# Attention softmax pipeline: squares turned at the head of the even step, placing in a loop, value products at the end of the odd step, one step sooner

### What does this kernel compute?

```python
def _attention(x, ctx, wq, wk, wv, wo, bo):
    B, N, _ = x.shape                       # 128, 64, 160
    M = ctx.shape[1]                        # 64
    q = (x @ wq).reshape(B, N, HEADS, DHEAD).transpose(0, 2, 1, 3)   # 20 heads of 64
    k = (ctx @ wk).reshape(B, M, HEADS, DHEAD).transpose(0, 2, 1, 3)
    v = (ctx @ wv).reshape(B, M, HEADS, DHEAD).transpose(0, 2, 1, 3)
    sim = jnp.einsum('bhid,bhjd->bhij', q, k) * SCALE
    attn = jax.nn.softmax(sim, axis=-1)
    out = jnp.einsum('bhij,bhjd->bhid', attn, v)
    out = out.transpose(0, 2, 1, 3).reshape(B, N, INNER)             # 1280 wide
    return out @ wo + bo

x = first_cross_attention(x, ctx_2048)      # 20 heads of 8, other weights
n = _layer_norm(x, ln1_g, ln1_b)
x = x + _attention(n, n, a1_wq, a1_wk, a1_wv, a1_wo, a1_bo)
n = _layer_norm(x, ln2_g, ln2_b)
x = x + _attention(n, context, a2_wq, a2_wk, a2_wv, a2_wo, a2_bo)
x = _geglu_ff(_layer_norm(x, ln3_g, ln3_b), ff_w1, ff_b1, ff_w2, ff_b2) + x
```

### What was edited?

On VectorE the turning of quad x - 2 moves from behind the maximum and the shift of quad x - 1 to ahead of them, and it now waits until the value products of the quad before are through; that wait leaves the SyncE program. SyncE's program is put in the same loop over groups as those of the other engines. On TensorE the value products of quad x - 2 stand at the end of the odd unit of step x; before, those of quad x - 3 stood in the even unit of step x (which is the next step for the same quad), behind the scores and the keys, or at x = 0 behind the queries. On ScalarE the two copies of the value products' results stand at the head of the even unit, ahead of the queries' copy; before, they stood behind the keys' copy. No arithmetic is changed.

```diff
@@ -279,6 +279,7 @@   def square(self, dve, g, w):
         dve.wait_ge(self.normed, n + 1)
         if real(before(g, w, 1)[0]):
             dve.wait_ge(self.landed, PLACING * n)
+            dve.wait_ge(self.valued, n)
         dve.transpose(self.squares(w).rearrange("p h n i -> p n h i"),
                       self.e[w % 3][:].rearrange("p r q (h j) -> p (r q) h j", h=2)).then_inc(self.squared, 1)
@@ -286,8 +287,6 @@   def place(self, sp, g, w):
         n = g * QUADS + w
         sp.wait_ge(self.squared, n + 1)
-        if real(before(g, w, 1)[0]):
-            sp.wait_ge(self.valued, n)
         for b in range(2):
@@ -583,8 +582,7 @@   SyncE
-            for g in range(last + 1):
-                body(g, min(g // GROUPS, 1), g - min(g // GROUPS, 1) * GROUPS, g < last, g > 0)
+            over_stages(sp, body)
@@ -655,16 +653,16 @@   ScalarE
+                    if not late and three:
+                        output(*before(g, x, 3), 0)
+                        if x != 3:
+                            output(*before(g, x, 3), 1)
                     if front:
                         queries_in(g, s)
                     if s == 7 and front:
                         output(g, 0, 1)
                     if front:
                         keys_in(g, s)
-                    if not late and three:
-                        output(*before(g, x, 3), 0)
-                        if x != 3:
-                            output(*before(g, x, 3), 1)
                     if front:
                         values_in(g, s)
@@ -691,11 +689,11 @@   VectorE
+                    if not late and two:
+                        sm.square(dve, *before(g, x, 2))
                     if not late and one:
                         sm.maximum(dve, *before(g, x, 1))
                         sm.shift(dve, *before(g, x, 1))
-                    if not late and two:
-                        sm.square(dve, *before(g, x, 2))
                     if late and one:
@@ -837,7 +835,7 @@   TensorE
-                    one, three = (front if x >= n else tail for n in (1, 3))
+                    one, two = (front if x >= n else tail for n in (1, 2))
@@ -854,16 +852,14 @@
                     if s == 0 and front:
                         project_queries(g, s)
-                    if s == 0 and tail:
-                        times_values(*before(g, x, 3))
                     if front:
                         project_keys(g, s)
-                    if s in (2, 4, 6, 8) and three:
-                        times_values(*before(g, x, 3))
                     if s == 5 and tail:
                         project_out(g - 1, 1)
                     if front:
                         project_values(g, s)
+                    if late and two:
+                        times_values(*before(g, x, 2))
```

### What did one profiled run look like?

The page is one execution under the profiler, slowest core; times in us unless marked ns, Lnnn a source line. Parts: engine busy times, 40 slices in busy tenths (PEclk is TensorE's granted clock), DMA queues, the critical chain, the costliest instruction groups (busy, mean ns, idle before and its releaser), DMA issues. The chain is left out here.

```text
span 2733.5 us, 89300 instructions
## 1 busy us (share of the span) xinstructions
PE 2584.9 (95%) x37888; PEld 2140.2 (78%) x37888; DVE 1584.7 (58%) x2449; ACT 1313.7 (48%) x2318; POOL 824.5 (30%) x584
## 2 busy tenths in 40 slices
PE   7989999899999999999999999999999999979999
PEld 5667777677787777877777888888888888867887
DVE  6887878665555555455556555454555555535554
ACT  6666666454445454445544444444444444422222
POOL 3433344323223222222222222223222222214443
PEclk9999999999999999999999999999999999989999
DMA  2222121332222222222233222222222222212221
GB/s 72 72 69 67 46 69 39 89 85 66 64 58 70 64 68 64 57 64 70 72 79 104 65 68 65 62 65 77 64 69 62 71 76 68 59 45 64 58 58 53
DMA packets 194350, 181.84 MB, mean 67 GB/s; under 512 B 25568, under 2 KB 153056, under 8 KB 194016
## 3 DMA queue, kind: packets, MB, share of 16 engines
q1 hardware_dynamic: 185376, 166.94, 23.6%
q10 hardware_dynamic: 8640, 9.70, 1.3%
HBM read 71.69 MB, written 20.97 MB: 34 GB/s over the span
## 5 line engine op out<-in xcount | busy, mean ns | idle before, releaser
L269 POOL TENSOR_TENSOR att_sm_e<-att_sm_e,att_sm_inverse 128x1024 f32<-128x1024 f32 x160 | 305.6, 1910 | 1406.9 <-DVE att_sm_inverse L260 1406.9
L623 ACT ACTIVATE att_keys<-att_sm_proj 128x512 f32<-128x512 f32 x320 | 191.8, 599 | 526.3 <-PE att_sm_proj L748 526.3
L814 PEld LDWEIGHTS att_sm_y<-att_wo,att_outs 128*128 128x128 f32 x2560 | 362.7, 191 | 19.8 <-issue 9.3
L814 PE MATMUL att_sm_y<-att_wo,att_outs 128*128 128x160 f32 x2560 | 371.9, 301 | 5.5 <-DVE ln_xo L474 4.8
L236 DVE TENSOR_REDUCE att_sm_top<-att_sm_scores 128x16 f32<-128x1024 f32 x160 | 195.6, 1222 | 248.5 <-PE att_sm_scores L783 248.0
L253 DVE TENSOR_REDUCE att_sm_total<-att_sm_e 128x16 f32<-128x1024 f32 x160 | 195.0, 1219 | 241.0 <-ACT att_sm_e L264 240.9
L631 ACT ACTIVATE att_values<-att_sm_proj 128x512 f32<-128x512 f32 x320 | 192.7, 602 | 223.3 <-PE att_sm_proj L767 222.6
L802 PEld LDWEIGHTS att_sm_out<-att_sm_placed,att_values 64*64 64x64 f32 x10240 | 169.2, 138 | 131.1 <-DMA att_sm_placed<-att_sm_e 89.2
L802 PE MATMUL att_sm_out<-att_sm_placed,att_values 64*64 64x64 f32 x10240 | 191.7, 225 | 72.4 <-DMA att_sm_placed<-att_sm_e 72.3
L644 ACT ACTIVATE att_outs<-att_sm_out 128x512 f32<-128x512 f32 x320 | 177.2, 597 | 170.9 <-PE att_sm_out L802 121.8
L616 ACT ACTIVATE att_queries<-att_sm_proj 128x512 f32<-128x512 f32 x320 | 190.3, 595 | 94.8 <-PE att_sm_proj L728 94.7
(11 more groups left out here) (175 smaller groups left out, 5536.3 us busy)
## 6 DMA issues: line engine op xcount, KB each, us to landing
att_sm_placed<-att_sm_e SPq DMA_DIRECT2D x1280, 64.0 KB, 2.0
x<-ln_xo SPq DMA_DIRECT2D x48, 320.0 KB, 2.7
ln_x<-x SPq DMA_DIRECT2D x48, 320.0 KB, 3.4
ln_xr<-x SPq DMA_DIRECT2D x48, 320.0 KB, 3.3
ip_c_x<-in_ctx SPq DMA_DIRECT2D x16, 512.0 KB, 5.0
att_c_x<-in_ctx SPq DMA_DIRECT2D x16, 512.0 KB, 5.2
ip_x<-in_x SPq DMA_DIRECT2D x16, 320.0 KB, 5.6
ln_xr<-in_x SPq DMA_DIRECT2D x16, 320.0 KB, 3.7
```

What stands on the lines that cost most here:

```text
L269: pool.tensor_tensor(e, e, self.inverse[:].rearrange("p r q -> p (r q)").unsqueeze(2).broadcast_to([P, 16, 64]), ALU.mult).then_inc(self.n ...
L623: act.activation(keys[s % RING][:], sm.proj[1][:], ACT.Copy).then_inc(k_in, 1)
L814: end = pe.matmul(sm.y[:, 0:DIM], outs[:, 2 * w + z, block], wo_sb[:, u, :], start=u == 0, stop=u == UNITS - 1)
```

### What were the times without the change?

| what | value |
| --- | --- |
| time, median of 3 runs (lowest to highest) | 2736.02 us (2733.59 to 2743.88) |
| profiled execution: time, span | 2735.43 us, 2733.5 us |
| PE busy | 2584.9 us (95%) |
| DVE, ACT, POOL busy | 1584.7 (58%), 1313.7 (48%), 824.5 us (30%) |
| self attention, 527 to 1400 us: PE busy, granted clock | 814.41 of 873.00 us, 0.98 |
| cross attention, 1420 to 2445 us: PE busy, granted clock | 1004.59 of 1025.00 us, 0.99 |
| value products (L802) on PE: all idle time before them that the placing DMAs ended | 72.3 us |
| one `square` (L282), one normalising (L269), one exponential (L264) | 1.234, 1.910, 1.054 us |
| one placing DMA (8 a quad): issue to landing | 2.0 us |

### Faster or slower?

Slower: a run takes 1.2% more time than it did.

The changed kernel took 2769.47 us (median of 4 runs, 2766.28 to 2776.00) against 2736.87 us (median of 4 runs), a ratio of 1.0119 with a 95% interval of 1.0092 to 1.0146: 1.2% slower. The profiled execution took 2768.69 us, its span 2766.8 us.

The account below looks back on a forecast made before the run. TensorE was taken to bound the kernel. 19 us more waiting in the self attention and 16 against 17.5 us in the cross attention gave some 18 us more, shaded to 14: 2750 us, range 2700 to 2783.

Parts of the forecast that it names:

- The gain is capped near 70 us.: TensorE's waits for placed squares, 53.1 us in self and 17.5 in cross attention, cap the gain, plus some clock.
- The ring.: Short self steps: value products 1.16, turning 1.23, placing 6.4 us make about 8.9 us with semaphores, no shorter than 8.78.
- The normalising on GpSimd: Short self steps: the turning may also wait for the normalising, which ends at 969.40, behind the start of the step.
- The head of a group.: First step of a self group: the turning stands behind the layer norm's parts, so TensorE waits about 2.4 us.
- The self attention's sum.: Self attention, 16 groups: 4.5 us of waiting a group against 3.3 before, so 19 us more.
- The cross attention's sum: Cross attention: about 1 us of new waiting at each group head, 16 us, against 17.5 us that may go.
- The shade of 4 us for the copies ahead of the exponential.: Whole kernel: 18 us more shaded to 14, since copies ahead of the exponential go away and may bring it forward.
- unshaded sum of 18: Self and cross attention together: some 18 us more of TensorE's waiting, before shading to 14.
- If SyncE's loop issues the DMAs more quickly: Self attention: with exponential and normalising a full microsecond earlier, most waits vanish, about 2685 us; faster by over 0.5%: 0.25.

### Why was the prediction right?

The prediction was 2750 us, slower; the kernel got slower, by 33 us instead of 14. It rested on two sums of TensorE's waits for the placed squares: 19 us more in the self attention, which came out near the measured 17.8 us but partly by luck, and a gain of 1.5 us in the cross attention, where the profile got 15.0 us longer. Main cause: the value products moved up in TensorE's program by more than the turned squares (the probabilities of a quad, 4 heads, turned on VectorE and set in place by eight DMAs) move up in time, so TensorE waits for the placing DMAs. Its idle time there went from 72.3 to 111.3 us, with its busy time unchanged (2584.9 and 2584.0 us). Each half was run by itself. The earlier turning alone took 2683.4 us, against 2733.4 of the kernel before on the same chip; adding the products' new place with what belongs to it (the copies ahead of the queries', the wait on VectorE, the loop) brought that to 2769 to 2770 us, 86 us more. The products' new place without the earlier turning took 3307 us, in a single run.

**"The gain is capped near 70 us."** This was the waiting for the placing that there was to win. Right, and the earlier turning alone took 50 us of it, with 23.2 us of waiting left. The change as a whole threw this gain away.

**The ring.** In a short step each quad's products, turning and placing wait for one another in a circle, which sets the shortest step. Said: products 1.16, turning 1.23, placing 6.4 us, about 8.9 us with the semaphores, no shorter than the 8.78 us of before. The timeline of the changed kernel in the self attention shows it:

```profile
853.96 1.22 DVE L253 TENSOR_REDUCE att_sm_total<-att_sm_e 128x16 f32<-128x1024 f32 x1 [1.12 <-ACT att_sm_e L264]
...
855.55 1.90 POOL L269 TENSOR_TENSOR att_sm_e<-att_sm_e,att_sm_inverse 128x1024 f32<-128x1024 f32 x1 [9.56 <-DVE att_sm_inverse L260]
...
856.72 1.16 PE L800 MATMUL att_sm_out<-att_sm_placed,att_values 64*64 64x64 f32 x64 [2.44 <-DMA att_sm_placed<-att_sm_e]
...
858.13 1.25 DVE L283 STREAM_TRANSPOSE att_sm_e<-att_sm_e 128x1024 f32<-128x1024 f32 x1 [2.66 <-PE att_sm_out L800]
...
866.38 1.16 PE L800 MATMUL att_sm_out<-att_sm_placed,att_values 64*64 64x64 f32 x64
```

The idle time in front of the turning names the products: VectorE had been free for 2.66 us, the normalising was through at 857.45, and the turning started at 858.13, right behind the products' end at 857.88. From there 1.25 and 6.4 us lead to 865.8, just ahead of the next products at 866.38. With SyncE's program written out, and the wait for the products taken off VectorE and put back on SyncE, the kernel took 1.0073 of the time of before instead of 1.0132, each on its own chip: this term is about a fifth of the 3.1% that lie between the earlier turning alone (0.9818) and the changed kernel with SyncE written out (1.0132), as an estimate, since the two intervals (1.0045 to 1.0101, 1.0098 to 1.0165) overlap slightly. The normalising on GpSimd, also named, is what the turning then waits for, 132.5 us in 84 waits.

**The head of a group.** Said: in a group's first step the turning stands behind the layer norm's parts, and TensorE waits about 2.4 us there. Measured: 2.65 us in the self attention and 0.88 us in the cross attention (said: about 1). Right in place and size. With the turning put ahead of those parts the wait fell to 0.40 and 0, but the kernel only from 2769 to 2758 us, since in the self attention the next quad's wait grew from 1.00 to 2.16 us. A sum that adds the waits step by step can't tell what the removal of one of them gives.

**The self attention's sum.** Said: 4.5 us of waiting a group against 3.3, 19 us in all. Measured: 4.86 against 3.40 us, on average of 14 groups. Up to the first transposes of the cross attention the profile is 17.8 us longer (they start at 1427.6 instead of 1409.8 us). That total has another make-up than forecast: 2.1 us of it stand ahead of the first group's own transposes (500.15 instead of 498.07 us), where nothing of the change has run yet; over the profiles of all seven kernels that point lies anywhere from 495.3 to 502.9 us. Another 9.3 us come in the first group, where the pipeline fills and the changed kernel waits 4.29, 1.17 and 2.94 us for the placing against 1.38 and 0.82; 2.0 us of these 9.3 are the products of quad 2, which now stand ahead of the second group. Groups 1 and 15 add 1.7 us. In the steady groups 2 to 14 only 4.7 us are left, although waiting grew by 16.3 us there (43.4 to 59.7), just as the sum had it. So the wait term was sized right, and that 17.8 us came so near the 19 of the sum is partly luck: what the clock gave back in the steady groups, the start took. The window of the changed kernel for these groups, and for 13 of the cross attention:

```profile
614.40:1366.10 751.70, 691.89 (x11137) 580.48 (x11129) 414.22 (x612) 370.93 (x611) 210.80 (x143) 0.99 0.26 64
1560.10:2394.30 834.20, 820.55 (x11812) 687.87 (x11804) 426.19 (x637) 385.36 (x637) 211.67 (x144) 1.00 0.26 66
```

Before, the first of these read 747.00 us long, 702.87 busy, clock 0.98. TensorE is idle 15.7 us more and busy 11.0 us less, at a granted clock of 0.99: in this profile the clock gave two thirds back. That isn't a fixed property of the change. With only SyncE's program written out, which costs nothing that shows, the same groups took 755.2 us, 699.9 of them busy at 0.98 with 55.3 us of waits, and the mean clock of the changed kernel's own four executions ran from 0.978 to 0.983. With the turning ahead of the norm's parts the clock was 0.98 too, with 701.0 us busy and 45.9 us of waits. So the clock doesn't follow the sum of the waits. The single waits show that much: in these groups of the changed kernel 13 waits are 2.26 to 2.50 us long, and behind only 4 of them the matmuls run slowly; with SyncE written out it is 9 of 12 like waits. What decides it stays open. The kernel with few and short waits (the earlier turning alone, 8.8 us, none over 1.21) had 1.00 throughout, and 690.37 us of busy time.

**The cross attention's sum is the step that failed.** Said: 16 us of new waits against 17.5 us that may go, a gain of 1.5 us. Measured: the waits went from 17.5 to 31.7 us. The new ones came as said, 1.06 us a group. The old ones didn't go, because they weren't where the sum took them to be: 15.5 of the 17.5 us lie behind the last group, where the pipeline empties, and the changed kernel has 15.6 us there (the last waits of each kernel; before, then after):

```profile
2434.64 1.98 PE L802 MATMUL att_sm_out<-att_sm_placed,att_values 64*64 64x64 f32 x64 [7.99 <-DMA att_sm_placed<-att_sm_e]
2443.14 1.99 PE L802 MATMUL att_sm_out<-att_sm_placed,att_values 64*64 64x64 f32 x64 [6.52 <-DMA att_sm_placed<-att_sm_e]
```

```profile
2466.14 1.98 PE L800 MATMUL att_sm_out<-att_sm_placed,att_values 64*64 64x64 f32 x64 [7.07 <-DMA att_sm_placed<-att_sm_e]
2475.98 1.99 PE L800 MATMUL att_sm_out<-att_sm_placed,att_values 64*64 64x64 f32 x64 [7.86 <-DMA att_sm_placed<-att_sm_e]
```

A line of 4 waits with a longest of 8.0 us was a sign of this that the sum passed over. The 13 steady cross groups are 19.2 us longer (815.0 to 834.2): 12.9 us of waits, 0.7 us of other idle time, and 5.6 us of busy time at a clock that reads 1.00 in both. The two groups ahead of them are 3.2 us shorter and the tail 0.9 us, which leaves 15.0 us from the stage's first transposes to its last value products. The sum had no term for busy time. Its 0.4 us a group lie in the first step, read at one group: from the first transposes to the scores of the next step it takes 13.84 us instead of 12.78, of which the wait is 0.65. The same busy time stands in the other kernels with the products' new place (820.4 us with SyncE written out, 820.3 with the wait back on SyncE, 819.3 with the turning ahead of the norm's parts), and not with the earlier turning alone (815.2), so it goes with the new order on TensorE; no run took it apart further.

**The shade of 4 us for the copies ahead of the exponential.** The exponential did come closer behind its shift, 0.03 us on average in the self groups instead of 1.84 (with the earlier turning alone, 0.62), but no time is seen to come of it. In the short self steps the turning is let go by the products, not by the normalising, so a sooner exponential has nobody to serve. The measured 33 us lie above the unshaded sum of 18 as well.

**"If SyncE's loop issues the DMAs more quickly"**, the way to 2685 us: it doesn't. With SyncE written out the kernel took 1.0132 of the time of before (1.0098 to 1.0165), the changed kernel 1.0119 (1.0092 to 1.0146), and a placing DMA lands 2.0 us after its issue in both. The Trainium skill, DMA: Bandwidth & Descriptors, "Anatomy of one DMA — SWDGE (gpsimd) path", gives a DMA a fixed cost of about 2.0 us, mostly completion and not setup, and adds its bytes over 436e3 a us; for 64 KB that would be some 2.15 us, an estimate from that page. Its text is on DMAs from GpSimd and these come from SyncE, yet the median of 2.0 us here is near it; no run splits it into setup and completion. Seven issues 0.59 us apart (the median) and the 2.0 us of the last come to 6.1 of the 6.4 us that eight of them take after the turning.

### What carries over to other kernels?

When a consumer is moved forward in one engine's program, count the time that its producer chain wins against the time that the consumer moves: here the squares came some 2.4 us sooner at most (maximum and shift, 1.2 us each, now follow the turning) and were wanted some 3 us sooner in a short self step (scores, queries and keys, 1.1, 1.0 and 0.9 us, now follow the products). Move the producer first and alone, and measure that; here it was worth 50 us, although it put maximum and shift behind the turning, and the second move took all of it and some 35 us more. A total of waits is read by its position before it is counted as something to win: few and long ones may be the pipeline's filling or emptying.

### What did the runs show of the hardware?

Waits of one length can leave TensorE's clock alone or bring it down. In the changed kernel the granted clock read 0.55 from 857.8 to 861.6 us, behind the wait of 2.44 us shown above, and 1.00 again from 861.6 us on. Behind the waits of 2.43 and 2.44 us at 1030, 1088 and 1263 us nothing slowed: of the 13 waits of 2.26 to 2.50 us in the steady self groups 4 had matmuls at the slow pace (below) with or right behind them, and 9 of 12 in the kernel with SyncE written out. In the kernel before, 5 of the 12 waits between 1 and 2 us had them too. Over the steady self groups the clock was 0.98 with 43.4 us of waits for the placing, 0.99 with 59.7 us, 0.98 with 55.3 us (SyncE's program written out), and 1.00 in the kernel that had 8.8 us, none of them over 1.21 us. Without the earlier turning (3307 us) it was 0.914 over the span, and the same matmuls took 2755.1 us of busy time instead of 2584.0.

A stretch at the lower level shows in single instructions. The projections of 512 columns behind that wait start 0.43 us apart (858.27, 858.70, 859.13 us), against 0.23 us at full clock, and the 64 value products took 1.98 us behind the waits of 7 to 8 us, against 1.16 us at full clock. The Trainium skill, TensorE: Matmul & The Clock Gate, "Part 1: The HAM clock gate (the "warmup" mystery)", has two levels, 1.2 and 2.4 GHz. The trace agrees: over such value products, from 2475.9 to 2478.0 us, the granted clock reads 0.50. Neither group of instructions doubles in full: the projections stand 1.9 times as far apart, the value products take 1.7 times as long.
